# Attention head by head, with filler pieces between the heads, and norm sums mixed with first-layer products

## The edit

- `attn_pieces`: `sc` of a unit becomes two pieces, one for each head. The order of a unit's turn was `nm(u-1)`, `sc(u)`, filler, `av(u-2)`, `tp(u-1, 0)`, filler, `tp(u-1, 1)`. It is now `sc(u, 0)`, `nm(u-1)`, filler, `tp(u-2, 1)`, filler, `sc(u, 1)`, filler, `tp(u-1, 0)`, filler, `av(u-2)`. Filler is spread over 71 places instead of 33.
- Waits follow: the scores of a head wait for the exponential of the same head in the unit before, where they waited for both heads; the wait for the layernorm's sums now stands ahead of the second head alone. Minimum and exponential of a head are issued with that head's piece. On TensorE the mask and score matmuls of the two heads no longer alternate.
- The second head's weights start at a fixed column (640) of P and PT.
- `build_order`: the sums of the layernorms A1, A2 and F0, which stood alone, are mixed with first-layer products or with the output projection `wo`. For that, four `a0` pieces leave each of the qkv stages of steps 0 and 1, and four leave the filler of the attention of step 1.
- The vectors have a semaphore of their own (`vec_in`); TensorE no longer waits for the small constants before its first product, and VectorE and ScalarE start after the vectors alone.

```diff
@@ -99,26 +99,35 @@
 def attn_pieces(n, fill=()):
 
 
-    out, k = [], 0
+    out, k, place = [], 0, 0
+
+    def spread():
+        nonlocal k, place
+        place += 1
+        upto = len(fill) * place // 71
+        out.extend(fill[k:upto])
+        k = max(k, upto)
+
     for u in range(16 + 2):
+        if u < 16:
+            out.append(("sc", n, u, 0))
         if 1 <= u <= 16:
             out.append(("nm", n, u - 1))
+        spread()
+        if u >= 2:
+            out.append(("tp", n, u - 2, 1))
+        spread()
         if u < 16:
-            out.append(("sc", n, u))
-        upto = len(fill) * (2 * u + 1) // 33
-        out += fill[k:upto]
-        k = max(k, upto)
+            out.append(("sc", n, u, 1))
+        spread()
+        if 1 <= u <= 16:
+            out.append(("tp", n, u - 1, 0))
+        if u < 17:
+            spread()
         if u >= 2:
             out.append(("av", n, u - 2))
             if (u - 2) % 4 == 3:
                 out.append(("ot", n, (u - 2) // 4))
-        if 1 <= u <= 16:
-            out.append(("tp", n, u - 1, 0))
-        upto = len(fill) * (2 * u + 2) // 33
-        out += fill[k:upto]
-        k = max(k, upto)
-        if 1 <= u <= 16:
-            out.append(("tp", n, u - 1, 1))
     return out
 
 
...
@@ -142,12 +151,13 @@
         o += a0_pieces(b, m, m + 1)
     o += weave(a0_pieces(1, 4, 5), ln_stats("A", 0))
     o += weave(a0_pieces(1, 5, 7), lap[0], 0.0, 0.7)
-    o += weave(qkv_pieces(0), a0_pieces(1, 7) + a0_pieces(2, 0, 1)) + ln_stats("A", 1)
+    o += weave(qkv_pieces(0), a0_pieces(1, 7))
+    o += weave(a0_pieces(2, 0, 1), ln_stats("A", 1))
     o += attn_pieces(0, weave(a0_pieces(2, 1), lap[1], 0.1, 0.6))
-    o += ln_stats("A", 2) + wo[0]
-    q = qkv_pieces(1)
-    o += weave(q, weave(a0_pieces(3, 0, 2), lap[2], 0.0, 0.4)) + ln_stats("F", 0)
-    o += attn_pieces(1, weave(a0_pieces(3, 2), hn[0], 0.5, 0.9))
+    o += weave(wo[0], ln_stats("A", 2)) + weave(a0_pieces(3, 0, 1), lap[2], 0.0, 0.8)
+    o += weave(qkv_pieces(1), a0_pieces(3, 1, 2))
+    o += weave(a0_pieces(3, 2, 3), ln_stats("F", 0))
+    o += attn_pieces(1, weave(a0_pieces(3, 3), hn[0], 0.5, 0.9))
     for n in range(NSTEP):
         l, b = n // NB, n % NB
         side = [("hal", n)]
...
@@ -377,7 +387,6 @@
 
         free = [None, None, None]
         n_sc = n_zn = n_ss = n_ro = n_ln = n_ot = 0
-        e.wait_ge(S["const_in"], 96)
         for p in self.order:
             k = p[0]
             if p in self.RB:
...
@@ -406,6 +415,7 @@
                 _, kind, i, j = p
                 q = self.LQ[kind, i]
                 if j == 0:
+                    e.wait_ge(S["const_in"], 80)
                     if n_sc:
                         e.wait_ge(S["p_exp"], 2 * n_sc)
                     if n_zn:
...
@@ -482,17 +492,19 @@
                 ins.then_inc(S["filled"], 1)
                 free[r] = ("v_sb", 4 * n + t + 1)
             elif k == "sc":
-                _, n, u = p
+                _, n, u, hd = p
                 g, t = u // 4, u % 4
                 if t == 0:
                     e.wait_ge(S["roped"], 8 * n + 2 * g + 2)
                 if u == 0:
                     e.wait_ge(S["zn"], 8 * n + 8)
-                    e.wait_ge(S["ss_ln"], 8 * n + 8)
-                if n_ln:
+                    if hd:
+                        e.wait_ge(S["ss_ln"], 8 * n + 8)
+
+                if hd and n_ln:
                     e.wait_ge(S["l_mr"], n_ln)
                 if n_sc:
-                    e.wait_ge(S["p_exp"], 2 * n_sc)
+                    e.wait_ge(S["p_exp"], 2 * n_sc + hd - 1)
                 before, own = self.window(n, t)
                 last = before + own - 1
 
...
@@ -506,26 +518,24 @@
 
                 edges = [(0, 0)] if before else []
                 edges.append((128, 128 * last))
+                h = slice(64 * hd, 64 * hd + 64)
                 for m0, o in edges:
-                    for hd in range(2):
-                        e.matmul(self.pS[:, 1024 * hd + o:1024 * hd + o + 128], self.EYE[:],
-                                 self.MASK[:, m0:m0 + 128], start=True, stop=False)
+                    e.matmul(self.pS[:, 1024 * hd + o:1024 * hd + o + 128], self.EYE[:],
+                             self.MASK[:, m0:m0 + 128], start=True, stop=False)
                 for i, (kslot, lo, hi, o) in enumerate(parts):
                     ends = i == len(parts) - 1 or parts[i + 1][3] // 512 > o // 512
-                    for hd in range(2):
-                        h = slice(64 * hd, 64 * hd + 64)
-                        ins = e.matmul(self.pS[:, 1024 * hd + o:1024 * hd + o + hi - lo],
-                                       self.QT[h, BT * g + 128 * t:BT * g + 128 * (t + 1)],
-                                       self.kt(g, kslot, lo, hi)[h, :], start=False, stop=ends)
+                    ins = e.matmul(self.pS[:, 1024 * hd + o:1024 * hd + o + hi - lo],
+                                   self.QT[h, BT * g + 128 * t:BT * g + 128 * (t + 1)],
+                                   self.kt(g, kslot, lo, hi)[h, :], start=False, stop=ends)
                 ins.then_inc(S["filled"], 1)
-                n_sc += 1
+                n_sc += hd
             elif k == "tp":
                 _, n, u, hd = p
                 U = 16 * n + u
                 w = 128 * sum(self.window(n, u % 4))
                 e.wait_ge(S["p_norm"], 2 * U + hd + 1)
                 for c in range(w // 128):
-                    o = 1280 * (U % 2) + w * hd + 128 * c
+                    o = 1280 * (U % 2) + 640 * hd + 128 * c
                     ins = e.transpose(self.pT[:, 128 * c:128 * (c + 1)], self.P[:, o:o + 128],
                                       self.EYE[:])
                 ins.then_inc(S["filled"], 1)
...
@@ -547,7 +557,7 @@
                 for kc in range(nch):
                     vt = 4 * (1 - n % 2) + t + kc if kc < before else 4 * (n % 2) + kc - before
                     for hd in range(2):
-                        o = 1280 * (U % 2) + 128 * (nch * hd + kc)
+                        o = 1280 * (U % 2) + 640 * hd + 128 * kc
                         ins = e.matmul(self.pO[64 * hd:64 * hd + 64, 128 * t:128 * (t + 1)],
                                        self.V[:, BT * vt + 64 * (2 * g + hd):
                                               BT * vt + 64 * (2 * g + hd + 1)],
...
@@ -689,23 +699,23 @@
                 e.copy(self.V[:, BT * vt:BT * (vt + 1)],
                        self.ring[self.RB[p]]).then_inc(S["v_sb"], 1)
             elif k == "sc":
-                _, n, u = p
+                _, n, u, hd = p
                 U = 16 * n + u
                 w = 128 * sum(self.window(n, u % 4))
-                for hd in range(2):
-                    cc = 2 * (U % 2) + hd
-                    e.wait_ge(S["s_min"], 2 * U + hd + 1)
-                    if hd == 0 and U >= 2:
-                        e.wait_ge(S["filled"], F["tp", n, u - 2, 1] if u >= 2 else F["tp", n - 1, u + 14, 1])
-                    e.activation(self.P[:, 1280 * (U % 2) + w * hd:1280 * (U % 2) + w * (hd + 1)],
-                                 self.pS[:, 1024 * hd:1024 * hd + w], AF.Exp,
-                                 bias=self.NM[:, cc:cc + 1], scale=-1.0,
-                                 accum_out=self.DEN[:, cc:cc + 1]).then_inc(S["p_exp"], 1)
+                cc = 2 * (U % 2) + hd
+                o = 1280 * (U % 2) + 640 * hd
+                e.wait_ge(S["s_min"], 2 * U + hd + 1)
+                if U >= 2:
+                    e.wait_ge(S["filled"],
+                              F["tp", n, u - 2, hd] if u >= 2 else F["tp", n - 1, u + 14, hd])
+                e.activation(self.P[:, o:o + w], self.pS[:, 1024 * hd:1024 * hd + w], AF.Exp,
+                             bias=self.NM[:, cc:cc + 1], scale=-1.0,
+                             accum_out=self.DEN[:, cc:cc + 1]).then_inc(S["p_exp"], 1)
             elif k == "tp" and p[3] == 1:
                 _, n, u, _ = p
                 U = 16 * n + u
                 w = 128 * sum(self.window(n, u % 4))
-                o = 1280 * (U % 2) + w
+                o = 1280 * (U % 2) + 640
                 e.wait_ge(S["filled"], F[p])
                 e.copy(self.PT[:, o:o + w], self.pT[:, 0:w]).then_inc(S["pt_b"], 1)
             elif k == "ot":
...
@@ -861,18 +871,16 @@
                 dst = self.kt(g, n % 2, 0, BT) if c % 2 == 0 else self.QT[:, BT * g:BT * (g + 1)]
                 e.tensor_tensor(dst, self.RA[:], self.RBT[:], op=OP.add).then_inc(S["roped"], 1)
             elif k == "sc":
-                _, n, u = p
+                _, n, u, hd = p
                 U = 16 * n + u
                 w = 128 * sum(self.window(n, u % 4))
-                for hd in range(2):
-                    cc = 2 * (U % 2) + hd
-                    if hd == 0:
-                        e.wait_ge(S["filled"], F[p])
-                    if hd == 0 and U >= 2:
-                        e.wait_ge(S["p_exp"], 2 * U - 2)
-
```

(19 more changed lines are left out.)

## The program it belongs to

```python
# layer "A": a gated product over the running sum of k*v, residual, layernorm
q, k, v = split(x @ W_qkv.T + b_qkv)
g = sigmoid(x @ W_gate.T + b_gate)
x = layernorm(x + q * cumsum(k * v, axis=1) * g)
x1 = x
# two transformer layers, HEADS = 8, DIM_HEAD = 64, WINDOW = 512, HID = 2730
for l in range(2):
    q, k, v = split(shift_token(x) @ wqkv[l])
    q, k = rotary_xpos(l2norm(q) * q_scale[l], l2norm(k) * k_scale[l])
    # each token sees the tokens up to 512 places before it
    x = x + local_attention(q, k, v) @ wo[l]
    h = layernorm(shift_token(x)) * ln_g[l] + ln_b[l]
    a, gt = split(h @ w1[l] + b1[l])
    x = x + (a * gelu(gt)) @ w2[l] + b2[l]
out = layernorm(x1 + x)
```

## The kernel as it stood

| What | Value |
|---|---|
| median of 3 runs | 2012.31 us |
| lowest, highest | 2008.63, 2171.58 us |
| the profiled execution | 2010.33 us |
| span of its slowest core (core 1) | 2008.8 us |
| busy share: TensorE (PE) | 86% |
| busy share: VectorE (DVE), ScalarE (ACT), GpSimd (POOL) | 48%, 39%, 9% |
| granted TensorE clock, mean of core 1 | 0.956 |
| chain that ended last: PE, DVE, ACT, issue | 66%, 17%, 7%, 7% |

### One profiled run, no edit

How to read it: one execution, slowest core, us unless ns; L and a number is a source line. 1 busy time by engine, 2 the same in 40 slices (tenths; PEclk the granted TensorE clock), 3 DMA queues, 4 the chain that set the end, 5 groups by cost and what they waited for, 6 DMA issues and landing times.

```text
span 2008.8 us, 31006 instructions; the slowest of 8 cores (1996.1 to 2008.8 us)
## 1 busy us (share of the span) xinstructions
PE 1737.1 (86%) x10064; PEld 798.3 (40%) x10064; DVE 970.7 (48%) x1707; ACT 780.1 (39%) x1433; POOL 172.7 (9%) x243
## 2 busy tenths in 40 slices
PE   6987777767987899789988998899888988989895
PEld 2433333333433444344434444444443434434341
DVE  2455655565247623662264246524664367343313
ACT  2444454554244523452344145514453346312211
POOL 3320110111000000000000000000000000000000
PEclk9998899898999999999999999999999999999997
DMA  9920000330743565656635643574346624578971
GB/s 158 165 51 11 1 22 13 65 61 1 122 92 58 97 112 87 110 104 117 107 64 106 126 73 82 90 125 78 61 85 137 120 44 85 100 163 139 169 149 46
DMA packets 40168, 180.53 MB, mean 90 GB/s; under 512 B 4176, under 2 KB 12624, under 8 KB 27344
## 3 DMA queue, kind: packets, MB, share of 16 engines
q0 software_dynamic: 28656, 157.30, 46.4%
q1 hardware_dynamic: 11360, 21.26, 3.1%
HBM read 323.25 MB, written 12.58 MB: 167 GB/s over the span
## 4 chain that ended last, share of the span: by engine, by line
PE 66%; DVE 17%; ACT 7%; issue 7%; DMA 2%; DVEq 1%; POOL 0%; ACTq 0%; POOLq 0%; SPq 0%
PE pR L578 28%; PE pR L597 11%; PE pR L401 9%; DVE NM L874 3%; PE pR L564 3%; ACT P L700 3%; PE pS L448 3%; PE pR L529 3%; PE pR L479 2%; PE pS L418 2%; DVE RBT L857 2%; PE pS L420 1%; DVE ZN L840 1%; PE pO L551 1%; PE pS L517 1%
## 5 line engine op out<-in xcount | busy, mean ns | idle before, releaser
L578 PE MATMUL pR<-HN,WA 128*128 128x512 bf16 (+1 forms) x2752 | 630.4, 388 | 23.8 <-DVE WA L938 23.8
L578 PEld LDWEIGHTS pR<-HN,WA 128*128 128x128 bf16 (+1 forms) x2752 | 274.5, 100 | 363.9 <-issue 57.2
L597 PE MATMUL pR<-WA 128*128 128x512 bf16 (+1 forms) x1408 | 349.9, 385 | 0.0
L938 DVE SCALAR_TENSOR_TENSOR WA<-pR,VEC,GT 128x512 bf16<-128x512 f32 (+1 forms) x176 | 131.9, 750 | 416.8 <-PE pR L578 362.2
L725 ACT ACTIVATE GT<-pR,VEC 128x512 bf16<-128x512 f32 (+1 forms) x176 | 120.9, 687 | 515.2 <-PE pR L578 504.8
L401 PE MATMUL pR<-XT,WA 128*128 128x512 bf16 x1024 | 257.0, 406 | 19.7 <-DMA MASK<-mask 12.6
L700 ACT ACTIVATE P<-pS,NM 128x640 bf16<-128x640 f32 (+4 forms) x256 | 184.0, 724 | 184.6 <-DVE NM L874 171.0
L874 DVE TENSOR_REDUCE NM<-pS 128x1 f32<-128x640 f32 (+4 forms) x256 | 177.4, 734 | 39.1 <-PE pS L517 38.0
L597 PEld LDWEIGHTS pR<-WA 128*128 128x128 bf16 (+1 forms) x1408 | 129.0, 98 | 165.4 <-issue 44.8
L529 PE MATMUL pR<-EYE,P 128*128 128x128 bf16 x1120 | 108.0, 224 | 72.6 <-DVE PT L896 54.1
L401 PEld LDWEIGHTS pR<-XT,WA 128*128 128x128 bf16 x1024 | 101.6, 103 | 148.2 <-issue 52.1
(11 more groups left out here) (88 smaller groups left out, 1562.2 us busy)
## 6 DMA issues: line engine op xcount, KB each, us to landing
WA<-w_i POOLq DMA_DIRECT2D x80, 1024.0 KB, 8.7
WA<-w_i POOLq DMA_DIRECT2D x64, 704.0 KB, 7.0
outT<-SB SPq DMA_DIRECT2D x32, 256.0 KB, 5.1
WA<-wa POOLq DMA_DIRECT2D x7, 1024.0 KB, 46.8
WQKV<-wqkv_i POOLq DMA_DIRECT2D x6, 1024.0 KB, 47.5
WA<-w_i POOLq DMA_DIRECT2D x8, 768.0 KB, 8.1
TAB<-rope SPq DMA_DIRECT2D x8, 512.0 KB, 4.3
x1h<-XT SPq DMA_DIRECT2D x4, 1024.0 KB, 5.0
```

The source lines that it names most:

```text
L578: ins = e.matmul(bank[0:wd, :], self.slot(i)[:, w0 + 128 * j:w0 + 128 * j + wd], self.HN[:, BT * j:BT * (j + 1)], start=(j == 0), stop=(j ...
L597: ins = e.matmul(bank, self.slot(i)[0:kk, 128 * pc:128 * (pc + 1)], self.hg(pc)[0:kk, :], start=(pc == 0), stop=(pc == NPC - 1))
L938: e.scalar_tensor_tensor(self.hg(c)[0:wd, :], self.ring[self.RB[p]][0:wd, :], self.vec(n // NB, O_B1A + c)[0:wd, :], self.GT[0:wd, g0:g0 + ...
```

## A guess before measuring

The prediction took the attention loop of both heads' scores, minima, exponentials and next scores to set the pace. Gains of 39 + 22 + 8 + 4 less 21 made 52 us, giving 1960 us, between 1925 and 2003.

## Measured

Run time went up by 3.0%.

The changed kernel is slower: the ratio of its time to that of the kernel before is 1.0303, 95% interval 1.0267 to 1.034. In microseconds that is 2069 to 2077 against 2009 to 2012. Some executions of either kernel ran several per cent longer at a lower granted clock and are left out of the ratio, so the medians over all runs (2076.73 and 2079.81) are not to be compared. The profiled execution took 2069.47 us, the span of its slowest core 2067.9 us.

What follows compares the result with a forecast made beforehand.

Steps and rivals of the forecast that it cites:

- what a unit's loop holds: Attention: separate waits shrink each head's loop to one minimum and one exponential; VectorE's 3.3 us a unit becomes the next limit.
- 39 us for half of the idle time in six steps: Attention of step 3 and five other w2-fed steps: half of 13.0 us idle goes in each, 6 x 6.5 = 39 us.
- 22 us in steps 0 and 1: Attention of steps 0 and 1, idling 21.1 and 27.7 us: 45% of that idle time goes, 22 us gained.
- 8 us for the wait for the norms: Ahead of the first scores: the 4.2 us wait, now behind filler or head 0, and its like in step 0, save 8 us.
- 4 us of granted clock: Steps 0 and 1, clock 0.92 and 0.89: fewer gaps give back some granted clock, say 4 us.
- 21 us against, for the heads' scores one after the other: Score matmuls no longer alternate: 0.54 us instead of 0.38 for 1280 columns, 0.16 us x 128 units, some 21 us lost.
- The earlier start brings nothing: Start of the kernel: the earlier start brings no gain that the prediction could see.
- The way named as the one to lose: TensorE waits at five points a unit, idle time stays, slower scores add 21 us: about 2030 us; slower overall 0.09.

## Review

### Why the prediction was wrong

It said 1960 us (1925 to 2003) and faster; the kernel got 3.0% slower, about 60 us.

**The step that failed: what a unit's loop holds.** A unit is one pair of heads and 128 queries; its weights are turned one head at a time through a single bank, which VectorE empties for head 0 and ScalarE for head 1. The prediction took it that the pace is set by a loop of scores, minima, exponentials and the next scores, that with a wait for each head this loop shrinks to one minimum and one exponential, and that VectorE's 3.3 us a unit would be the next limit. It followed the data of one head and left out the order of the engines. The change puts ScalarE's copy of head 1's turned weights of unit u-2 behind the exponential of head 0 of unit u, and puts what needs the emptied bank into the same unit: TensorE's turning of the next head 0, and behind it `av` (weights times v) and the next unit's scores. So the scores of one unit wait for the exponential of the unit before after all, by way of a copy that has nothing to do with them. In the kernel before, this copy stood behind exponentials too, but there the next unit's scores, a place for filler (products of other stages, strewn in to keep TensorE busy) and an `av` came before TensorE used the bank again. The chain of waits shows the new loop as one closed chain of 4.30 us without filler (0.6 scores, 0.8 minimum, 0.9 exponential, 0.6 copy, 0.4 turning, 0.4 `av`, the rest hand-overs), and the units of a full step took 4.63 us on average where they had taken 3.94.

The loop that the change set out to shorten was seldom what held the kernel before. TensorE waited 9.7 us for exponentials ahead of scores in the whole execution, against 54.1 us for VectorE's copy and 31.5 us for ScalarE's.

**The main cause, by experiment, is the place of that one copy.** With the same pieces, the same matmuls and the same order on TensorE and VectorE, and only ScalarE's copy put ahead of that exponential, TensorE's wait for it fell from 95.4 to 29.4 us, the attention of a full step from 78 to 70 us, and the kernel from 1.0303 to 1.0002 of the time before. That is all of the loss against the kernel before. The other half of the change, the mixed norm sums and the earlier start, took 0.9954 of that time when run alone, so a loss of about 0.5% in attention stays. Where the head-1 turning itself was put ahead instead, ScalarE's copy was free but VectorE's copy came to stand behind a minimum; TensorE waited 100.2 us for that one and the kernel stayed at 1.0269.

**39 us for half of the idle time in six steps.** It did not come. Cut at the first mask and the last `av` matmul, the attention of step 3 idled 10.9 us before (the prediction's wider window gave 13.0) and 13.0 after; over the six steps fed by products of the second FFN matrix it was 63.2 us before and 70.3 after.

**22 us in steps 0 and 1.** Their attention went from 99.0 and 112.1 to 115.7 and 118.7 us, the second with four filler pieces less. First-layer filler between the turning of head 0 and `av` sits in the closed chain; with no filler in that place these two took 108.6 and 109.6 us.

**8 us for the wait for the norms.** Mis-sized: 4.1 and 4.2 us before, 3.8 and 3.7 after. The wait now stands ahead of head 1's scores, but in the first unit no filler piece comes between head 0's scores and them, so head 0 alone covers it. The mixed norm sums and the earlier start run by themselves, 0.46% or 9 us faster, did not gain here: the same two waits were 4.1 and 4.3 us. Where the gain was earned the traces do not settle; at the end of step 1's attention that kernel stands 3.5 us behind the kernel before.

**4 us of granted clock.** The wrong way, and put down without a working. The clock was 0.91 and 0.88 in the attention of steps 0 and 1 and went to 0.88 and 0.81. In the trace after, TensorE idled 3.17 us ahead of a turning at 222.6 us, and the eight-matmul filler piece behind it took 3.62 us with the clock granted at 0.50 (1.2 GHz), where others took 1.9. The fall is one of these two stages: over the whole span the profiled cores had 0.956 before and 0.963 after.

**21 us against, for the heads' scores one after the other.** The mechanism was right and the size too small. The prediction's 0.54 us for 1280 columns does not follow from its row: six 512-column products in 1.47 us make it 0.61 us, and the term some 30 us. In the trace before, the instruction behind the alternating matmuls of both heads starts 0.38 us after the first of them; in the trace after, the one behind the matmuls of a single head also starts 0.38 us after the first. That is 0.38 us more for a unit of step 3, and so, as an estimate from above (the units of steps 0 and 4 have fewer keys), 48 us for 128 units. Busy time of the score matmuls went from 55.2 to 108.8 us, and step 3's attention has 7.3 us more of TensorE time. The page "TensorE: Matmul & The Clock Gate" of the Trainium skill, "Part 3: Packing small matmuls — row/col tiling", states that matmuls over fewer than 128 rows can run at the same time in the same array, each at a tile position of its own. The trace agrees for the two heads' 64 rows, by the 0.38 us just given.

What this costs in time is open. With the scores together again TensorE's busy time fell by 24 us and the kernel got slower (1.0538), but that edit also made both heads wait for the same exponential, 47.2 us of it. In the kernel with ScalarE's copy ahead of the exponential, the six steps idle 39 us at most (63.2 before) while TensorE is busy for 369 us at least (342 before; some matmul records are missing from that trace, so these are bounds), and its attention takes 622 us over the eight steps against 617. So once the copy is out of the way at least 24 us of the idle time does go, of the 39 that the prediction hoped for, and longer TensorE work takes its place. That the lost overlap is most of this longer work is argued, not shown: no run has the copy ahead and the heads' scores alternating.

**The earlier start brings nothing: right, as far as the traces show.** TensorE no longer waited for the constants and waited for its input instead: 14.1 us for the first product, 12.6 before. With the same start in the other kernels the longest such wait was between 10.7 us (mixed norm sums and earlier start alone) and 15.2 us (both heads' scores together again), so the difference says nothing.

**The way named as the one to lose,** that TensorE waits at each of the finer order's five stops a unit and the idle time stays, was the right family and gave too small a time, 2030 us. It was thought of as idle time that stays, not as a chain that grows.

Not tried: a buffer of its own for head 1's turned weights.

### What to carry to other kernels

When engines go through one list in order, follow the loop of a software pipeline through every engine's program, not through the data alone: write down, for each engine, what stands ahead of each instruction that frees a shared buffer. A copy out of a single buffer belongs ahead of the long operation that waits for another engine, where it can run during that wait; here that one place was worth 3% of the kernel. When a wait is taken out and another of the same length appears under a new name (95 us for ScalarE's copy, 100 us for VectorE's, which empties the same bank), look for another loop through the same buffer before taking the first theory for refuted.

### What the runs showed of the hardware that was not expected

The two heads' score matmuls, 64 rows each, overlapped almost fully when they alternated: from the first of them to the next instruction it was 0.38 us for both heads' together, as long as for one head's alone. Their busy time was 55.2 us for 784 of them against 108.8 us when each head's came alone, at nearly the same mean of 250 and 248 ns for one. A split that looks free, since no matmul is added, doubled it. Not all of such a rise is lost overlap of rows: the mask matmuls, which use all 128 rows, also went from 47.9 to 69.5 us when the heads were split.
